# Attention on one core: the six blocks of each score stack, interleaved row by row in place of one after another

## What was changed

Row r of block i moves from partition 16 i + r of the stack to partition 6 r + i, for q and k alike. The number of transfers, their sizes, their order and the matmuls stay as they are; the sum over the 96 rows is taken over the same products in another order.

```diff
             def to_stack(b, qk, which):
 
+
                 stack, blocks = ((q_stack, Q_BLOCKS), (k_stack, K_BLOCKS))["qk".index(qk)]
                 src = parts[qk][:, b % 2, which].rearrange("p m t -> p (m t)")
                 for i, part in enumerate(blocks):
                     if part == which:
-                        sp.dma_start(stack[HD * i:HD * i + HD, b % STACKS], src).then_inc(stack_landed[b % STACKS], 16)
+                        sp.dma_start(stack[i:PROD:BLOCKS, b % STACKS], src).then_inc(stack_landed[b % STACKS], 16)
```

## The program it belongs to

```python
x = layernorm(x)                                # xn below; x0 is the input
kqv = xn @ Wqkv + bqkv                          # 16 heads of 16 features each
scores = einsum('bsnh,btnh->bnst', k, q) / 4    # sum over the 16 features of a head
scores = triu(scores) + -10000 * tril(ones, -1) # causal mask
attn = softmax(scores, axis=2)
out = einsum('bnkq,bknh->bqnh', attn, v) @ Wo + bo
result = x0 + out + einsum('bsi,oi->bso', fp8_round_trip(xn), w_fp8 * scale)
```

## Baseline

| | us |
|---|---|
| median of 3 runs | 220.62 (220.2 to 221.98) |
| the profiled execution | 221.36 |
| span of its trace | 219.0 |
| TensorE busy | 175.6 (80% of the span) |
| VectorE busy | 154.4 (70%) |
| GpSimd busy | 147.8 (67%) |
| ScalarE busy | 107.1 (49%) |
| mean granted TensorE clock | 0.935 |

### Its profile

The page is one execution under the profiler, slowest core; times in us unless marked ns, Lnnn a source line. Parts: engine busy times, 40 slices in busy tenths (PEclk is TensorE's granted clock), DMA queues, the critical chain, the costliest instruction groups (busy, mean ns, idle before and its releaser), DMA issues.

```text
span 219.0 us, 4991 instructions
## 1 busy us (share of the span) xinstructions
PE 175.6 (80%) x1823; PEld 142.7 (65%) x1823; DVE 154.4 (70%) x275; ACT 107.1 (49%) x178; POOL 147.8 (67%) x315
## 2 busy tenths in 40 slices
PE   5795984072798979798989898989899679899863
PEld 5684864061687859586968696868777566656552
DVE  5699799542557988987698689778976866623342
ACT  2652652100245567554757474666564455595410
POOL 7879479960117997899399749956995937585300
PEclk9998899658558999999999999999999999999999
DMA  6999999999603690866098319614941001001011
GB/s 184 279 150 130 157 219 152 165 131 147 106 13 72 117 106 16 144 73 126 12 141 97 100 52 135 108 57 77 135 89 47 0 7 48 7 1 51 0 48 49
DMA packets 21708, 20.54 MB, mean 94 GB/s; under 512 B 2605, under 2 KB 21254, under 8 KB 21510
## 3 DMA queue, kind: packets, MB, share of 16 engines
q1 hardware_dynamic: 20166, 18.91, 53.0%
q10 hardware_dynamic: 1518, 1.31, 2.4%
HBM read 3.22 MB, written 2.10 MB: 24 GB/s over the span
## 4 chain that ended last, share of the span: by engine, by line
PE 42%; DVE 20%; DMA 10%; POOL 9%; ACT 8%; issue 8%; ACTq 1%; DVEq 0%; POOLq 0%
DMA q_stack<-max_rows 8%; PE bankA L1211 6%; DVE row_max L868 5%; PE pso L1174 5%; PE bankA L1282 4%; PE ps L1141 4%; POOL probs L473 3%; PE pso L1182 3%; PE ps L1119 2%; DVE nr L883 2%; PE bankA L1228 2%; PE ps L1121 2%; DVE xn L321 2%; DVE q_rest L898 2%; DMA x_all<-in_L_attn_x_dram 2%
## 5 line engine op out<-in xcount | busy, mean ns | idle before, releaser
L868 DVE TENSOR_REDUCE row_max<-ps 128x4 f32<-128x1024 f32 (+1 forms) x48 | 58.2, 1217 | 21.3 <-PE ps L1121 14.1
L473 POOL TENSOR_SCALAR_AFFINE_SELECT probs<-probs 128x256 f32<-128x256 f32 x120 | 48.9, 441 | 31.2 <-ACT probs L606 30.9
L606 ACT ACTIVATE probs<-ps 128x1024 f32<-128x1024 f32 (+1 forms) x46 | 45.9, 1006 | 23.5 <-PE ps L1141 18.8
L1141 PE MATMUL ps<-q_stack,k_stack 99*128 99x256 bf16 x128 | 20.3, 283 | 6.3 <-DMA q_stack<-max_rows 5.9
L1119 PE MATMUL ps<-k_stack,q_stack 96*128 96x128 bf16 x128 | 19.9, 232 | 0.7 <-DVE row_max L868 0.6
L1121 PE MATMUL ps<-k_stack,q_stack 125*128 125x128 bf16 x128 | 19.8, 231 | 0.0
L1141 PEld LDWEIGHTS ps<-q_stack,k_stack 99*128 99x128 bf16 x128 | 10.9, 100 | 11.9 <-DMA q_stack<-max_rows 4.8
L276 POOL TENSOR_SCALAR q_parts<-q_rest 128x256 bf16<-128x256 f32 x16 | 6.5, 426 | 14.4 <-DVE q_rest L898 14.4
L1174 PE MATMUL pso<-probs,v_sb 128*32 128x256 f32 x240 | 16.1, 385 | 0.0
L1119 PEld LDWEIGHTS ps<-k_stack,q_stack 96*128 96x128 bf16 x128 | 13.2, 104 | 2.3 <-DVE row_max L868 1.7
L628 ACT ACTIVATE o_raw<-pso 128x512 f32<-128x512 f32 x14 | 8.4, 599 | 12.8 <-PE pso L1182 7.7
(11 more groups left out here) (195 smaller groups left out, 460.1 us busy)
## 6 DMA issues: line engine op xcount, KB each, us to landing
q_stack<-q_parts SPq DMA_DIRECT2D x48, 128.0 KB
k_stack<-k_parts SPq DMA_DIRECT2D x48, 128.0 KB
x_all<-in_L_attn_x_dram SPq DMA_DIRECT2D x8, 256.0 KB, 6.1
out_dram<-y SPq DMA_DIRECT2D x7, 256.0 KB, 2.2
y<-in_L_attn_Wqkv_dram ACTq DMA_DIRECT2D x3, 256.0 KB, 4.0
k_stack<-k_stack SPq DMA_DIRECT2D x3, 256.0 KB
q_stack<-q_stack SPq DMA_DIRECT2D x3, 208.0 KB
y<-in_L_attn_Wo_dram ACTq DMA_DIRECT2D x1, 256.0 KB, 6.0
```

The costliest lines, as they stand in the source:

```text
L473: ins = pool.affine_select(out=v[:, h:h + 2], in_=v[:, h:h + 2], compare_op=ALU.is_ge, fill=0.0, base=0, pattern=[[0, 2], [1, P]], channel ...
L606: act.activation(probs_of(b, i)[:, cols], soft(b, c % SLOTS)[:, cols], ACT.Exp, scale=SCALE).then_inc(exp_done, 1)
L868: dve.tensor_reduce(dst, src, AX_X, ALU.max).then_inc(max_done, 1)
L1141: mm = pe.matmul(ps[:, h * S:h * S + S], k_stack[0:K_SOFT, s, hh, 0:P], q_stack[0:K_SOFT, s, hh, :], start=True, stop=True)
```

## Measured

| | before | changed |
|---|---|---|
| median, us | 220.41 | 213.09 |
| profiled execution, us | 221.36 | 213.87 |
| its span, us | 219.0 | 211.5 |
| mean granted TensorE clock | 0.935 | 0.941 |

The account below looks back on a forecast made before the run. The prediction took slow stack transfers into 16 neighbouring partitions to bound the start-up of some 55 us, and no transfers to bind later. 7.9 + 1.7 + 1.4 = 11.0 us off 220.62 gave 209.6 us, range 206.5 to 215.5.

Parts of the forecast that it names:

- rival B: Stack transfers: wide targets help, but reads of `parts` bind at 150 to 160 GB/s; time 213.9 us, chance 0.11.
- the first step: Opening of turn 0: phase2(0, 0) starts at 47.0 in place of 54.96, 7.9 us sooner.
- The rate of a stack transfer: Start-up: spread target rows lift stack transfers from 129 to 148 GB/s to SP's issue pace, 208 GB/s.
- Rival A: Stack transfers: copying inside the core, not the narrow target, sets 129 GB/s; no change, 220.6 us, chance 0.09.
- rival C: SP's issue per scattered transfer grows from 0.60 to 1.59 us; about 229.6 us; chance 0.05, shared with other losses.
- Queues that no longer grow: Start-up: with transfers at SP's pace of 208 GB/s, the DMA queues stop growing.
- First and second hole: TensorE's holes of 3.41 us before phase1(1, 0) and 4.53 us before phase2(0, 0) close: 7.9 us, low end 6.
- Turn 0's clock and turn 1's wait: Turn 0 regains 1.7 us by a higher TensorE clock; turn 1 loses its 1.40 us wait for the maxima.
- The steady stage: Later turns: no wait for a transfer lies there, so the change gains 0 and turns keep their 20.8 us.

Follow-up runs that it names:

- e1: Copy-only kernel without the computation, phases of 8 transfers of 128 KB differing only in rows written: 99 GB/s at step 1, 338 to all 128 rows.
- e8: Changed kernel with two GpSimd Newton steps moved behind causal(1, 3) and 32 idle transposes ahead of transpose_max(0): 211.31 us, ratio 0.966 to before.
- e6: Changed kernel with two GpSimd Newton steps of turn 1 moved from ahead of causal(1, 2) to behind causal(1, 3): 212.06 us, ratio 0.969 to before.
- e9: Changed kernel with GpSimd's residual additions of batches 1 to 6 issued one turn later: 211.29 us, ratio 0.970 to before.
- e5: The changed kernel itself, measured and traced once more: 213.38 us, ratio 0.977 to before.
- e11: Changed kernel with four groups of 6 idle transposes in TensorE's holes of the last 16 us: 210.87 us, ratio 0.970 to before.
- e3: Changed kernel with interleaved rows for batches 4 to 7 only, blocks of 16 neighbours for batches 0 to 3: 219.56 us, ratio 1.000 to before.
- e10: Kernel before the change with residual additions of batches 1 to 6 issued one turn later: 220.57 us, ratio 1.015 to before.

## Review

### Why the prediction was right, and where it was off

The direction, the cause and the place held; 213.09 lies in the range, 3.5 us above the forecast. By the number alone it falls in the stretch given to rival B (213 to 216), but nothing that rival B said came: the rate rose past its 160 GB/s, the first step came whole and the wait of turn 1 for the maxima was gone.

*The rate of a stack transfer* held. The 129 to 148 GB/s came from the narrow target: 99 to 189 in e1 by rows alone, 225 in the kernel. Rival A and rival B's ceiling of 150 to 160 fall by e1's wide copy, 338 GB/s inside the core. SP's issue stayed at 0.60 us at the median (rival C), though single ones reached 1.58 us (1.18 before); its pace does bind in the first stretch, 205 GB/s at a share of 0.75. "Queues that no longer grow" held for that stretch only. The maxima's transfer was put at some 3.1 us, as in an idle queue; e8 shows 6.12. In the changed kernel it had 5.4 us, from 41.16 to the opening of turn 0, and was hidden there behind the wait for the FFN weight.

*First and second hole*: forecast 7.9, the opening of turn 0 came 8.4 sooner. Some 1.3 of it was luck: in the profiled execution before, the clock had fallen for 3.4 us at about 20 us, and 40.33 stands where 41.65 did. In e6 and e9, whose clock also fell early, at 20.1 and 19.8 us, turn 0 opens at 47.8 and 47.7, so the step is worth some 7.2. The 0.91 us wait for the FFN weight on VectorE, named as a risk, took the difference.

*Turn 0's clock and turn 1's wait*: forecast 1.7 + 1.4 = 3.1, and turn 0 shortened by 24.89 - 21.54 = 3.35. The clock had risen by 53.85 (the 12 matmuls of L1212 take 1.70 us of the chain there, not 2.93), and the maxima no longer delayed turn 1.

*The steady stage, "so 0"*, is the step that failed. The 11.0 us of the forecast were read off TensorE's waits, and I took it that what TensorE gains up to turn 1 it keeps; growing turns were named as a risk, but for another reason (writes across all partitions). But GpSimd, which was idle for 9.6 and 4.1 us ahead of the first masks of turn 0 before, has from q's parts on a row of work without a gap: 25.7 us of it to causal(1, 2) in the changed kernel. It came 9.6 us sooner, its mask for causal(1, 2) 10.3 (83.1 against 93.4), while TensorE came 11.8: 1.5 us of the lead were lost in waiting for it (e5, e6, e9). Behind that wait the clock fell for 3.4 us in both traces of the changed kernel, which cost another 1.4 (e5 against e11). 11.8 - 1.5 - 1.4 = 8.9 is what turn 2 shows.

*Around the end* I had no term. The two last projections took 1.58 us each in place of 0.91, since the clock fell between 203 and 204 us in the profiled execution (0.90 and 1.26 us in e5, where it fell between 206 and 207): 0.3 to 1.6 us over the last 28. The kernel before and e3, which starts with its layout, were spared this (26.3 both), but e10, which has that layout too, lost 0.8 us (27.1; the clock fell between 213 and 214, and its last projection took 1.59). Of the eight traces with interleaved rows in the start-up and no transposes in the tail seven lost 0.3 to 1.6 us, of the three with the layout before one did; whether the change makes the fall more frequent stays open. Together 9.1 - 1.6 = 7.5, the difference of the spans.

### What to carry to other kernels

A copy into 16 rows of SBUF went 1.8 to 2.0 times as fast when no more than two of them shared a way in, which a step of 2, 4, 6 or 8 gave and a step of 1 or 3 didn't; a DMA share near 1 with low GB/s is the sign to look for. When a stall is removed, follow the next engine through the turns behind it, instruction by instruction, and subtract where its row of work has no gap: TensorE's lead is worth only what the engine that feeds it also gains. And a transfer of 24 KB on a queue of its own took 12.4 us behind the other queue's backlog, and 6.1 us in e8 with the faster rows.

### What was not expected of the hardware

Rows 32 apart share their way in so fully that bands at 0 and 32 in turn (101 GB/s) are no better than one band (99), and even bands on four different sets of ways, one transfer behind the other, reach 125, not a multiple: transfers issued in turn on two queues hardly added up there. The clock fell behind a wait of only 2.1 us in turn 1 in e5 and stayed up in e11 behind one of 1.07 us and in e6 behind one of 1.78 us in turn 2. The changed kernel's executions had spans from 209.2 to 212.5 us with mean clocks of 0.967 and 0.934; with gains of 1 us at stake, the turns' openings in the trace tell more than the medians.
